# A new order of work on three engines in the dense stage of a two-layer graph network

### Which function is being tuned?

```python
h = (1.0 + eps) * x + agg                 # x: layernorm and relu of the input
h = relu(_ln(h @ w1 + b1, g1, be1))       # 256 -> 1024, _ln over 1024
h = relu(_ln(h @ w2 + b2, g2, be2))       # 1024 -> 1024
y = h @ w3 + b3                           # 1024 -> 256
out = relu(_ln(x + y, bn_g, bn_b))        # _ln over 256: the "output norm"
x1 = x_in + out                           # x_in: the kernel's input
h2 = relu(_layernorm(x1))
table = h2 @ W + b                        # with two attention columns per head
```

### What was edited?

On DVE the sum of squares (`tensor_reduce`) of both hidden layers goes; the three additions that replace it (`folded`: 8 blocks to 4, to 2, to 1) are on POOL. The square of layer 1 goes from DVE to ACT (one activation over all 8 blocks), the square of layer 2 stays on DVE and stands in the body before. The multiplication by `bn_g` and the addition of `bn_b` go from DVE to POOL. The order within the bodies of ACT, DVE and POOL is new: the f16 parts of h (`high_h`, `low_h`) move from the start of a body to the end of the one before, and the second row norm from the next body into the same one. PE's order is not touched. In `edges1` 103 semaphore increments on DVE stand ahead of its loop.

```diff
+            def settled(ins):
+                ins.then_inc(pool_chain, 1)
+                pool.wait_ge(pool_chain, 1)
+                pool.sem_inc(pool_chain, -1)
+            def folded(j):
+                pool.wait_ge(sq_ready[j], 1)
+                pool.sem_inc(sq_ready[j], -1)
+                settled(pool.tensor_tensor(a[j][:, 0:4, :], a[j][:, 0:4, :], a[j][:, 4:8, :], ALU.add))
+                settled(pool.tensor_tensor(a[j][:, 0:2, :], a[j][:, 0:2, :], a[j][:, 2:4, :], ALU.add))
+                pool.tensor_tensor(ssq[j][:], a[j][:, 0, :], a[j][:, 1, :], ALU.add).then_inc(ssq_ready[j], 1)
             def body(i, p):          # POOL
...
+                if has(i, 1):
+                    pool.wait_ge(acc_free, 1)
+                    pool.sem_inc(acc_free, -1)
+                    pool.tensor_copy(acc[0:TN, bass.ds(i - 1, 1), 0:TW].rearrange("p a c -> p (a c)"), zero[0:TN, :].broadcast_to([TN, TW]))
+                if has(i, 0):
+                    folded(0)
+                if has(i, 3):
+                    pool.wait_ge(o_normed, 1)
+                    pool.sem_inc(o_normed, -1)
+                    settled(pool.tensor_tensor(o[:], o[:], bc["bn_g"][:], ALU.mult))
+                    pool.tensor_tensor(o[:], o[:], bc["bn_b"][:], ALU.add).then_inc(o_scaled, 1)
                 if has(i, 2):
                     pool.wait_ge(hx_ready, 32)
                     pool.sem_inc(hx_ready, -32)
                     pool.tensor_tensor(hx[:, 0, :], hx[:, 0, :], bc["b3"][:], ALU.add).then_inc(hb_ready, 1)
                 if has(i, 1):
...
+                    folded(1)
...
+            def squares():           # ACT
+                act.wait_ge(act_chain, 1)
+                act.sem_inc(act_chain, -1)
+                act.wait_ge(a1_free, 1)
+                act.sem_inc(a1_free, -1)
+                act.activation(a[0][:], z[0][:], ACT.Square).then_inc(sq_ready[0], 1)
...
             def body(i, p):          # ACT
-                if has(i, 0):
-                    act.wait_ge(h_done, 1)
-                    act.sem_inc(h_done, -1)
-                    act.activation(hh[:], h_ps, ACT.Copy, scale=1.0 / WS).then_inc(hh_ready, 1)
                 if has(i, 0, 1):
                     turned(i + 1)
                 if has(i, 0):
                     biased(0, "b1", 0)
                     biased(0, "b1", 1)
+                if has(i, 3):
+                    row_deviation(0)
                 if has(i, 2):
                     deviation(1)
-                    activated(1, 0, "g2", "be2")
+                if has(i, 0):
+                    squares()
                 if has(i, 4):
...
                     act.activation(h2t[:], g_ps, ACT.Relu).then_inc(h2t_ready, 1)
+                if has(i, 2):
+                    activated(1, "g2", "be2")
+                    high(1, 0)
                 if has(i, 0):
                     deviation(0)
+                if has(i, 3):
+                    row_deviation(1)
                 if has(i, 1):
                     biased(1, "b2", 0)
-                if has(i, 3):
-                    row_deviation(0)
+                    biased(1, "b2", 1)
                 if has(i, 0):
-                    activated(0, p, "g1", "be1")
-                if has(i, 1):
-                    biased(1, "b2", 1)
-                if has(i, 3):
-                    row_deviation(1)
+                    activated(0, "g1", "be1")
+                if has(i, 0, 1):
+                    high_h()
+                if has(i, 0):
+                    high(0, p)
...
-            def squares(j):          # DVE
-                dve.wait_ge(z_ready[j], 1)
-                dve.sem_inc(z_ready[j], -1)
-                dve.tensor_tensor(a[j][:], z[j][:], z[j][:], ALU.mult).then_inc(chain_sem, 1)
...
-                dve.tensor_reduce(ssq[j][:], a[j][:].rearrange("p k n -> p n k"), AX, ALU.add).then_inc(chain_sem, 1)
...
+            def squares():
+                dve.wait_ge(z2_ready, 1)
+                dve.sem_inc(z2_ready, -1)
+                dve.tensor_tensor(a[1][:], z[1][:], z[1][:], ALU.mult).then_inc(sq_ready[1], 1)
...
+            one = tiles_of(nc, DVE, table, -1, RING + 4)      # edges1, DVE
...
+            for _ in range(103):
+                dve.sem_inc(lines, 1)
```

More of the change, by code:

```diff
@@ L781, in nodes @@
         z_done = [sem(f"z{j}_done") for j in (1, 2)]
-        z_ready = [sem(f"z{j}_ready") for j in (1, 2)]
+        z2_ready = sem("z2_ready")
+        a1_free = sem("a1_free")
+        sq_ready = [sem(f"sq{j}_ready") for j in (1, 2)]
         ssq_ready = [sem(f"ssq{j}_ready") for j in (1, 2)]
@@ L793, in nodes @@
         prow_ready, prow_stored = sem("prow_ready"), sem("prow_stored")
+        o_normed, o_scaled = sem("o_normed"), sem("o_scaled")
         row_var = [sem(f"row_var{j}") for j in (0, 1)]
         row_coef = [sem(f"row_coef{j}") for j in (0, 1)]
-        act_chain, st_kept = sem("act_chain"), sem("st_kept")
+        act_chain, pool_chain, st_kept = sem("act_chain"), sem("pool_chain"), sem("st_kept")
         chain_sem = sem("chain")
@@ L886, in body @@
                 if has(i, 1):
-                    pool.wait_ge(acc_free, 1)
-                    pool.sem_inc(acc_free, -1)
-                    pool.tensor_copy(acc[0:TN, bass.ds(i - 1, 1), 0:TW].rearrange("p a c -> p (a c)"), zero[0:TN, :].broadcast_to([TN, TW]))
+                    folded(1)
             pool.wait_ge(ready, 1)
@@ L1049, in biased @@
                 if half:
-                    ins.then_inc(z_ready[j], 1)
+                    ins.then_inc((act_chain, z2_ready)[j], 1)
             def deviation(j):
@@ L1060, in row_deviation, with activated @@
                 act.activation(rrow[:, j:j + 1], mv3[:, j, 1:2], ACT.Sqrt, bias=lneps[0:TN, :]).then_inc(row_coef[j], 1)
-            def activated(j, slot, g, be):
+            def squares():
[4 more added lines that the diff above has]
+                act.activation(a[0][:], z[0][:], ACT.Square).then_inc(sq_ready[0], 1)
+            def activated(j, g, be):
                 act.wait_ge(zn_ready[j], 1)
@@ L1068, in activated, with high @@
                 ins.then_inc(act_chain, 1)
+            def high(j, slot):
                 act.wait_ge(act_chain, 1)
@@ L1071, in activated, with high_h @@
                 act.activation(ah[j][:, slot], a[j][:], ACT.Copy).then_inc(ah_ready[j], 1)
+            def high_h():
+                act.wait_ge(h_done, 1)
+                act.sem_inc(h_done, -1)
+                act.activation(hh[:], h_ps, ACT.Copy, scale=1.0 / WS).then_inc(hh_ready, 1)
             turned(0)
+            high_h()
             def body(i, p):
-                if has(i, 0):
-                    act.wait_ge(h_done, 1)
-                    act.sem_inc(h_done, -1)
-                    act.activation(hh[:], h_ps, ACT.Copy, scale=1.0 / WS).then_inc(hh_ready, 1)
                 if has(i, 0, 1):
@@ L1153, in _ @@
             dve.sem_inc(st_kept, 1)
+            dve.sem_inc(a1_free, 1)
             def front(i, p):
@@ L1167, in front @@
                 dve.sem_inc(acc_free, 1)
-            def squares(j):
-                dve.wait_ge(z_ready[j], 1)
-                dve.sem_inc(z_ready[j], -1)
-                dve.tensor_tensor(a[j][:], z[j][:], z[j][:], ALU.mult).then_inc(chain_sem, 1)
-                dve.wait_ge(chain_sem, 1)
-                dve.sem_inc(chain_sem, -1)
-                dve.tensor_reduce(ssq[j][:], a[j][:].rearrange("p k n -> p n k"), AX, ALU.add).then_inc(chain_sem, 1)
-                dve.wait_ge(chain_sem, 1)
-                dve.sem_inc(chain_sem, -1)
-                dve.sem_inc(ssq_ready[j], 1)
+            def squares():
+                dve.wait_ge(z2_ready, 1)
+                dve.sem_inc(z2_ready, -1)
+                dve.tensor_tensor(a[1][:], z[1][:], z[1][:], ALU.mult).then_inc(sq_ready[1], 1)
             def scaled(j, read=None):
@@ L1196, in low @@
                 dve.sem_inc(a_split[j], 1)
+                if j == 0:
+                    dve.sem_inc(a1_free, 1)
             def row_stats(j, src):
@@ L1214, in row_norm, with low_h @@
                 return dve.tensor_scalar(dst, src, mv3[:, j, 0:1], rrow[:, j:j + 1], ALU.subtract, ALU.mult)
+            def low_h():
+                dve.wait_ge(hh_ready, 1)
+                dve.sem_inc(hh_ready, -1)
+                dve.scalar_tensor_tensor(out=hl[:], in0=h_ps, scalar=1.0 / WS, in1=hh[:],
+                                         op0=ALU.mult, op1=ALU.subtract).then_inc(h_split, 1)
             front(0, 0)
             dve.sem_inc(u_ready, 1)
+            low_h()
             def body(i, p):
[L1220 to L1239, removed]
                 if has(i, 3):
@@ L1251, in body @@
                     row_stats(0, o[:])
+                if has(i, 1):
+                    low(0, 1 - p)
+                if has(i, 2):
+                    scaled(1)
+                if has(i, 3):
+                    row_norm(0, o[:], o[:]).then_inc(o_normed, 1)
+                if has(i, 0, 1):
```

(26 more changed lines are left out.)

### What did one profiled run look like?

How to read it: one execution, slowest core, us unless ns; L and a number is a source line. 1 busy time by engine, 2 the same in 40 slices (tenths; PEclk the granted TensorE clock), 3 DMA queues, 4 the chain that set the end, 5 groups by cost and what they waited for, 6 DMA issues and landing times. The chain is left out here.

```text
span 3754.3 us, 86337 instructions
## 1 busy us (share of the span) xinstructions
PE 2620.8 (70%) x25602; PEld 2278.6 (61%) x25603; DVE 2636.2 (70%) x5897; ACT 1392.8 (37%) x3567; POOL 1655.7 (44%) x1747
## 2 busy tenths in 40 slices
PE   0067777777776778888888887884666777777663
PEld 0056666666665677878778787773555555555552
DVE  3477777777776477777777777765777767777777
ACT  1543444444443455555555555551111111111110
POOL 0177777777776000000000000003677676767664
PEclk9998999999998899999999999986878777787886
DMA  5255555555554000000000000003555555555553
GB/s 161 119 152 151 156 153 154 153 152 153 154 154 139 11 27 22 26 27 21 27 22 26 27 21 27 24 22 104 159 154 155 152 151 151 153 156 156 151 153 113
DMA packets 203582, 393.32 MB, mean 105 GB/s; under 512 B 45287, under 2 KB 98027, under 8 KB 202899
## 3 DMA queue, kind: packets, MB, share of 16 engines
q0 software_dynamic: 75552, 209.66, 20.2%
q1 hardware_dynamic: 125750, 182.11, 15.8%
q10 hardware_dynamic: 2222, 0.87, 0.1%
HBM read 360.28 MB, written 32.20 MB: 105 GB/s over the span
## 5 line engine op out<-in xcount | busy, mean ns | idle before, releaser
L1442 POOL DMA_INDIRECT a_rows<-tab_scratch,a_srcs x784 | 772.4, 985 | 335.3 <-issue 200.8
L522 POOL DMA_INDIRECT rows<-tab_scratch,idx x784 | 768.6, 980 | 244.4 <-issue 222.1
L1507 PE MATMUL sum_ps<-feat,a_hot 128*125 128x264 f32 x1960 | 650.1, 493 | 283.9 <-PEq L1546 232.8
L1507 PEld LDWEIGHTS sum_ps<-feat,a_hot 128*125 128x125 f32 x1960 | 453.2, 241 | 396.7 <-issue 298.1
L925 PE MATMUL z_ps<-ah,w2h 128*128 128x125 f16 x3200 | 605.2, 232 | 0.0
L925 PE MATMUL z_ps<-al,w2h 128*128 128x125 f16 x3200 | 603.8, 230 | 0.0
L925 PE MATMUL z_ps<-ah,w2l 128*128 128x125 f16 x3200 | 602.3, 230 | 0.0
L885 POOL TENSOR_TENSOR hx<-hx,bc_b 125x256 f32<-125x256 f32 x50 | 36.6, 732 | 1230.4 <-POOLq L889 1212.7
L562 PE MATMUL mlp_ps<-ewa,eab 128*128 128x256 f16 x788 | 203.4, 290 | 300.9 <-PEq L558 300.8
L1067 ACT ACTIVATE a<-z,c_be,c_g 128x125 f32<-128x125 f32 x800 | 316.7, 479 | 235.4 <-ACTq L1065 235.4
L1454 ACT ACTIVATE feat<-d 128x32 f32<-128x32 f32 x196 | 45.0, 230 | 950.7 <-ACTq L1453 950.7
(11 more groups left out here) (211 smaller groups left out, 6172.9 us busy)
## 6 DMA issues: line engine op xcount, KB each, us to landing
ea<-edge_t SPq DMA_DIRECT2D x394, 128.0 KB
dstb<-dst_flat SPq DMA_DIRECT2D x196, 256.0 KB, 3.8
rows<-tab_scratch,idx POOLq DMA_INDIRECT x784
a_rows<-tab_scratch,a_srcs POOLq DMA_INDIRECT x784
tab_scratch<-prow SPq DMA_DIRECT2D x50, 128.9 KB
acc<-x SPq DMA_DIRECT2D x5, 1250.0 KB
h_scratch<-h SPq DMA_DIRECT2D x10, 625.0 KB
tab_scratch<-tb SPq DMA_DIRECT2D x10, 625.0 KB
```

The source lines that it names most:

```text
L522: pool.indirect_dma_start(rows[:, s, k, :], None, dram["tab0"], bass.IndirectOffsetOnAxis(ap=idx[:, s, k:k + 1], axis=0),).then_inc(rows_r ...
L1442: pool.indirect_dma_start(rows[:, b % RING, k, :], None, dram["tab1"], bass.IndirectOffsetOnAxis(ap=srcs[:, c:c + 1], axis=0),).then_inc(r ...
L1507: ins = pe.matmul(out[:], hot[:, h, k, :], feat[:, row, k, :], start=(k == 0), stop=(k == CB - 1))
```

### How long did it take before?

| | before |
|---|---|
| time, median of 3 | 3762.34 us |
| profiled execution, own time | 3756.14 us |
| profiled execution, span | 3754.3 us |
| PE busy | 2620.8 us (70%) |
| DVE busy | 2636.2 us (70%) |
| ACT busy | 1392.8 us (37%) |
| POOL busy | 1655.7 us (44%) |

### What was expected?

DVE's in-order list was taken to bound the loop, PE close behind. Closing 4.5 us of PE waits, plus 0.8 from the clock, less about 1 of new waits, nets about 4.2 us per body, 197 us: 3565 us, range 3525 to 3650.

### Faster or slower?

The kernel now needs 5.6% less time.

| | before | after |
|---|---|---|
| time, median | 3760.15 us (10 runs) | 3546.31 us (9 runs) |
| ratio, 95% interval | | 0.9436 (0.9421 to 0.9451) |
| profiled execution, own time | 3756.14 us | 3543.86 us |
| profiled execution, span | 3754.3 us | 3542.1 us |
| dense stage (first low part of h to last table row) | 1340.1 us | 1115.9 us |

One of the nine executions of the kernel after took 6419.12 us, in a slower state of the chip, and the ratio leaves it out.

The account below looks back on a forecast made before the run.

Parts of the forecast that it names:

- The first step: Dense-stage loop: bound by DVE's in-order list with semaphore gaps (DVE busy 18.5 us of 25.7 per body), PE close behind.
- The second step: Dense-stage body: PE's waits for layer 2's sums (2.0 us), h's low part (1.6), second row norm (0.75) close; about 1 new.
- The third step: Dense-stage body: a steadier PE may recover part of the clock lost at 0.93, perhaps 0.8 us per body.
- The count of 47 bodies: Dense stage: about 47 full bodies over which the saving per body counts; 4.5 us removed from each is 212 us.
- The price of POOL's work: POOL per body: two 875-element folds at 5.0 us plus two 256-element operations at 1.5, about 8 us in all.
- The 103 increments: Semaphore increments on DVE ahead of the second edge stage's loop: a cost of at most some 7 us.
- The way to end slower: Dense stage: POOL's folds at twice their price beside DVE, PE and DVE stall; body 27 us, time 3823; slower 0.07.

### Why was the prediction right, and what it missed?

The forecast was 3565 us in a range of 3525 to 3650; measured were 3546.31 us against 3760.15 before, 5.6% less.

The main cause: the body of the dense stage fell from 25.6 to 21.3 us, because DVE's list lost work and because the order let PE find its inputs ready. Of these 4.25 us, 2.8 are idle time of PE (4.5 to 1.7 us per body) and 1.4 are its granted clock (0.93 to 1.00). The dense stage took 1340 us before and 1116 us after. It needs both halves of the change. With the new order and the work left where it was, the dense stage took 1459 us; with the work moved and the old order, 1342 us. In the new order DVE stands waiting for the deviations, above all layer 2's (4 us per body when all work stayed on it), which it can afford only with a shorter list. In the old order the work saved turned into waiting for the longer way through ACT and POOL (6.9 us per body before DVE's two scalings). Each half was left out in one way only; another filling of the gap that the new order leaves on DVE was not tried.

The first step was that the loop is bound by DVE's list with PE close behind. In the new order this fits: with the two sums alone off DVE the dense stage was 1221 us, with layer 1's square and the output norm's scale alone off it 1309 us, with all of it 1116 us. For the old order, of which it was said, the runs don't bear it out: 6 us off the list, by the longer way through ACT and POOL, brought nothing. The prediction added the two halves up and didn't see that each alone is worth nothing or less.

The second step, that three PE waits of 4.5 us close while about 1 us of new ones comes, was a little too hopeful. Two closed; h's low part kept 1.0 us of its 1.6, and layer 1's sums cost 0.64 us. Idle fell by 2.8 us per body, not 3.5. The forecast named the two places correctly (layer 1's squares through ACT and POOL; its late activation, since ACT makes h's high part right behind it). Layer 2's square one body ahead carries most of the order: with it alone put back into the next body, and its sum with it, the dense stage took 1406 us, with PE waiting 5.0 us per body for layer 2's sums.

The third step, 0.8 us from the clock, was too small: the granted clock went from 0.93 to 1.00 and PE's busy time per body from 21.1 to 19.6 us, which is 1.4 us. The two misses cancel, which is luck, and 4.2 us per body were forecast where 4.25 were measured. The count of 47 bodies was low; 49 bodies give 208 us, the emptying pipeline 16 us more, and the part behind the dense stage gave 10 us back.

The price of POOL's work was right in sum: 5.5 us for the two folds (5.0 forecast) and 1.45 for the scale (1.5). What was missed is that DVE pays too. Its busy time fell by 3.6 us per body and not by 6, because some of its operations take longer while POOL runs (the two scalings together about 1 us, the copy behind the table row and an addition about 0.5 us each).

The 103 increments were the term most misread. They were counted as a cost of at most 7 us. They cost somewhat more: the run of increments spans 9.5 us, and the stretch behind the dense stage grew by 10 us (with 71 and 64 of them, in two other runs, by 8.6 and 7.0 us). But without them the kernel took 3677.45 us: they hold the loop of the second edge stage at its old place in DVE's program, and at a place 103 instructions earlier the part of the program behind the dense stage took 138 us longer, and the whole time lies outside the forecast's range. The forecast came out right because the change already contained them. It hadn't seen this risk, and that was luck too.

The way to end slower that it named, folds at twice their price, didn't come about. A fold is slowed by a fifth beside DVE (2.75 us against 2.27 with the same folds in the old order, where the scalings of z kept nearly their 1.20 us).

### What carries over to other kernels?

When several in-order engines feed one another, price a move of work together with the place it leaves: look at what the engine would do in the gap, and what the longer way through other engines makes it wait for. Here a new order that put a wait ahead of the bounding engine paid only once that engine had slack, and the slack paid only once the order used it. When an experiment changes the length of an engine's program, read it by stages and compare the packets of the instruction queue before trusting its whole time.

### What did the runs show of the hardware?

The place of a loop in an engine's program can cost much: here 138 us, where the whole change brought 214. With 103 instructions fewer ahead of it in DVE's program, the loop of the second edge stage loads instructions on its trips (264 packets of 8 KB in the run, against 34), and the part of the program behind the dense stage grows from 1189 to 1327 us. With DVE's program 103 instructions longer, in the run that left all work on DVE, that part took 1365 us, with 264 packets again. The Trainium skill, page "Advanced Engine Details and Errata", section "ISA Cache", says that an engine's instruction cache holds two lines of 256 instructions. Counted in the compiled program, the loop is 420 instructions of DVE, at 1842 to 2261 after. By this figure of the Trainium skill, an estimate with lines cut from the program's start puts the loop into two lines there, and into three when it stands 103 earlier or later. The recurring loads fit that; no run here shows the size of the cache or of a line. The increments that move the loop are 21 ns each but stand about 93 ns apart (103 of them from 2396.5 to 2406.0 us):

```profile
L1756 DVEq EVENT_SEMAPHORE  x103: 21/21/21, 2396.5 to 2406.0; - x103
```

A long wait of PE cost more than its own length here. With the new order and all work left on DVE, PE idled 4.57 us in one body and then made layer 1's products in 5.0 us at a granted clock of 0.50 (1.2 GHz). In the kernel after it idled 1.04 us at the same place and made them in 2.7 us at 1.00 (2.4 GHz).

DVE and POOL slow each other. One scaling of z takes 1.20 us alone and 2.17 us beside POOL's fold; the fold's second addition takes 0.63 us alone and 1.37 us beside DVE. In the timeline of DVE after (start us, us):

```profile
1806.88 1.20 DVE L1223 TENSOR_TENSOR z<-z,rstd 128x1000 f32<-128x1000 f32 x1
...
1818.34 2.17 DVE L1223 TENSOR_TENSOR z<-z,rstd 128x1000 f32<-128x1000 f32 x1
```

and of POOL:

```profile
1812.26 0.63 POOL L888 TENSOR_TENSOR a<-a 128x250 f32<-128x250 f32 x1 [0.18 <-POOLq L881]
...
1818.21 1.24 POOL L887 TENSOR_TENSOR a<-a 128x500 f32<-128x500 f32 x1 [4.05 <-POOLq L886]
1819.63 1.37 POOL L888 TENSOR_TENSOR a<-a 128x250 f32<-128x250 f32 x1 [0.18 <-POOLq L881]
```

POOL's first addition starts 0.13 us ahead of the scaling and keeps its 1.24 us; the scaling ends about 1 us late, and the second addition, which starts while the scaling runs, is the one that is stretched. With the sums back on DVE all 54 scalings of a stretch take 1.20 us. The Trainium skill, page "SBUF — State Buffer", section "SBUF: two separate sides", says that a DVE instruction with two inputs in SBUF, like this scaling, and a POOL instruction that reads SBUF share a pair of ports: the one that starts first holds it for its whole instruction, and the other is blocked. These lines agree: the scaling is about 1 us late behind the 1.24 us addition. It reaches small operations as well: the copy of 16 columns behind each table row has a median of 667 ns after, against 175 before and 175 again with the sums back on DVE. One such copy, and the addition on POOL beside it:

```profile
1810.85 1.24 POOL L887 TENSOR_TENSOR a<-a 128x500 f32<-128x500 f32 x1 [1.88 <-POOLq L886]
...
1811.45 0.67 DVE L1318 COPY st<-prow 125x16 f32 x1 [0.43 <-DVEq L1315]
```

The copy ends as the addition does, at 1812.1 us. It stands right ahead of h's low part in DVE's list, and ACT had h's high part, which that needs, ready at 1811.64 us. So part of the 1.0 us that PE still waits for h's low part comes from this.
